# A decoder layer: where attention's parameters and the experts' second weights are loaded, and one table of coefficients instead of two

**Profiler page.** How to read it: one execution, slowest core, us unless ns; L and a number is a source line. 1 busy time by engine, 2 the same in 40 slices (tenths; PEclk the granted TensorE clock), 3 DMA queues, 4 the chain that set the end, 5 groups by cost and what they waited for, 6 DMA issues and landing times. The chain is left out here.

```text
span 3391.0 us, 56459 instructions
## 1 busy us (share of the span) xinstructions
PE 3044.8 (90%) x16590; PEld 1689.9 (50%) x16591; DVE 2327.4 (69%) x4582; ACT 976.8 (29%) x2134; POOL 1949.1 (57%) x1967
## 2 busy tenths in 40 slices
PE   7999968999999999999949999999959999999992
PEld 6777742333333333333326666666636666666661
DVE  5888868888888888888739999999833222222326
ACT  5777740000000000000026556665621111111111
POOL 4555559888888888898724555555522222222220
PEclk9999989999999999999969999999969999999996
DMA  3555551121112112111142333333222222332326
GB/s 113 173 173 170 167 166 47 50 71 49 49 53 74 49 49 66 54 49 49 35 122 69 115 114 105 107 96 100 94 89 45 45 45 45 45 46 44 46 45 206
DMA packets 287091, 282.68 MB, mean 83 GB/s; under 512 B 73536, under 2 KB 260416, under 8 KB 282944
## 3 DMA queue, kind: packets, MB, share of 16 engines
q1 hardware_dynamic: 239552, 222.13, 21.9%
q0 software_dynamic: 25728, 34.75, 6.0%
q10 hardware_dynamic: 21760, 25.17, 2.2%
HBM read 153.64 MB, written 128.33 MB: 83 GB/s over the span
## 5 line engine op out<-in xcount | busy, mean ns | idle before, releaser
L863 PE MATMUL sc_state<-sc_z,nident 64*64 64x512 f32 x2040 | 546.9, 604 | 90.9 <-POOL sc_z L807 72.4
L807 POOL TENSOR_TENSOR sc_z<-sc_u,sc_coef 128x512 f32<-128x512 f32 x510 | 538.0, 1055 | 128.3 <-DVE sc_u L848 128.3
L863 PE MATMUL sc_state<-sc_x,ident 64*64 64x512 f32 x2048 | 553.3, 610 | 30.2 <-POOL sc_x L786 20.9
L1810 POOL DMA_INDIRECT x_d<-e_y,e_to x136 | 212.0, 1559 | 598.7 <-ACT e_y L1791 577.0
L786 POOL TENSOR_TENSOR sc_x<-sc_kv 128x512 f32<-128x512 f32 x512 | 540.0, 1055 | 13.0 <-DMA sc_kv<-kv_d 13.0
L863 PE MATMUL sc_o_p<-sc_r_prod,ident 64*64 64x512 f32 x2048 | 524.8, 589 | 0.8 <-issue 0.8
L841 DVE TENSOR_TENSOR sc_prod<-sc_state,sc_coef 128x512 f32<-128x512 f32 x510 | 352.2, 691 | 212.1 <-PE sc_state L863 197.5
L1825 DVE COPY e_h_t<-e_ht_p 128x512 f32<-128x512 f32 x136 | 94.1, 692 | 418.3 <-PE e_ht_p L1756 418.3
L863 PEld LDWEIGHTS sc_state<-sc_z,nident 64*64 64x64 f32 x2040 | 124.6, 131 | 488.1 <-issue 487.5
L933 ACT COPY sc_o<-sc_o_p 128x256 f32<-128x256 f32 x64 | 20.7, 375 | 1203.5 <-PE sc_o_p L863 1203.5
L825 DVE TENSOR_TENSOR sc_r_prod<-sc_state,sc_coef 128x512 f32<-128x512 f32 x512 | 348.8, 681 | 1.7 <-PE sc_state L863 1.7
(11 more groups left out here) (245 smaller groups left out, 5361.0 us busy)
## 6 DMA issues: line engine op xcount, KB each, us to landing
coef_d<-coef SPq DMA_DIRECT2D x64, 512.0 KB, 3.5
sc_coef<-coef_d SPq DMA_DIRECT2D x32, 1024.0 KB, 5.1
e_x<-xs_d SPq DMA_DIRECT2D x136, 128.0 KB, 2.0
kv_d<-coef SPq DMA_DIRECT2D x64, 256.0 KB, 4.3
sc_kv<-kv_d SPq DMA_DIRECT2D x64, 256.0 KB, 5.9
bg_in<-bg_d SPq DMA_DIRECT2D x32, 512.0 KB, 3.8
m_send_row<-x_d SPq DMA_DIRECT2D x64, 256.0 KB, 3.0
x_in<-in_x_dram SPq DMA_DIRECT2D x32, 256.0 KB, 4.1
```

Source lines behind the costliest of these rows:

```text
L807: pool.tensor_tensor(wide(z[:, h]), by_i(u[:, :, h]), by_j(coef[:, slot(r, B_)]), ALU.mult).then_inc(z_ok[h], 1)
L863: last = pe.matmul(dst[to * HP:(to + 1) * HP], weights[rows, row * HP:(row + 1) * HP], src[rows], start=start, stop=stop, skip_group_check ...
L1810: pool.indirect_dma_start(x2_d, bass.IndirectOffsetOnAxis(to[:, m, 0:1], 0), y[:, s], None, compute_op=ALU.add).then_inc(added, 16)
```

**Starting point.**

- median of three runs: 3392.93 us (3389.73 to 3396.79)
- the profiled execution: 3392.78 us, span 3391.0 us
- TensorE busy: 3044.8 us (90%)
- VectorE busy: 2327.4 us (69%)
- GpSimd busy: 1949.1 us (57%)
- ScalarE busy: 976.8 us (29%)
- bytes moved by DMA: 282.68 MB, mean 83 GB/s
- ScalarE waiting for the second store of a tile's coefficients, projection: 83.2 us in 30 waits
- VectorE waiting for ScalarE's exponentials, projection: 42.4 us in 31 waits
- GpSimd waiting for the recurrence's loads: 13.0 us, one wait

**Computes.**

```python
def step(S, xs):                      # recurrence, for each token in turn
    r_t, w_t, k_t, v_t, a_t, b_t = xs # six coefficients, projected from x
    sa = jnp.einsum('bhij,bhj->bhi', S, a_t)
    S = S * jnp.exp(w_t)[:, :, None, :] + sa[..., None] * b_t[:, :, None, :] + v_t[..., None] * k_t[:, :, None, :]
    o_t = jnp.einsum('bhij,bhj->bhi', S, r_t)
    return (S, o_t)
...
x = _layernorm(x + rwkv(x))           # o normalised by head, + bonus, * gate, @ W_o
x = _layernorm(x + xattn(x, ctx))     # softmax(q k^T / 4) v, @ Wo + bo
x = _layernorm(x + moe(x))            # top 2 of 8: silu(x w1) * (x w3) @ w2
```

**Modification.** Attention's twelve parameters are loaded by SyncE in the recurrence, behind its first loads, instead of at the head of attention. The experts' second weights are loaded in attention's third to sixth round, a quarter in each, instead of at its head. The six coefficients stand in one tensor, a tile is stored by one DMA instead of two, and the recurrence reads its two parts out of that tensor. All engines of attention wait for the parameters' semaphore.

```diff
-        coef_d = dram("coef_d", (B, Q, T, NC4 * G))
-        kv_d = dram("kv_d", (B, Q, T, (NC6 - NC4) * G))
+        coef_d = dram("coef_d", (B, Q, T, NC6 * G))
...
# projection
-                        act.wait_ge(stored[s], (i + 1) * 64)
+                        act.wait_ge(stored[s], (i + 1) * 32)
...
-                        for dst, part in ((coef_d, slice(0, NC4)), (kv_d, slice(NC4, NC6))):
-                            sp.dma_start(dst[bass.ds(b, 1), :, t * P:(t + 1) * P].rearrange("o q t f -> t (o q) f"),
-                                         coef[:, s, t, :, part].rearrange("p q n g -> p q (n g)")).then_inc(stored[s], 16)
+                        sp.dma_start(coef_d[bass.ds(b, 1), :, t * P:(t + 1) * P].rearrange("o q t f -> t (o q) f"),
+                                     coef[:, s, t].rearrange("p q n g -> p q (n g)")).then_inc(stored[s], 16)
...
# recurrence
-        coef_v = coef_d.rearrange("b q t f -> (b q) t f")
-        kv_v = kv_d.rearrange("b q t f -> (b q) t f")
+        coef_v = coef_d[:, :, :, 0:NC4 * G].rearrange("b q t f -> (b q) t f")
+        kv_v = coef_d[:, :, :, NC4 * G:].rearrange("b q t f -> (b q) t f")
...
                 others(0)
+                for dst, src in loads:
+                    sp.dma_start(dst, src, allow_slow_non_contiguous=True).then_inc(s_params, 16)
                 with sp.Fori(1, NBK // 2) as i:
...
# attention
             def _(sp):
-                for dst, src in loads:
-                    sp.dma_start(dst, src, allow_slow_non_contiguous=True).then_inc(S["wld"], 16)
                 w2_v = d["L0_ffn_moe_w2"].rearrange("e (m p) n -> p (e m) n", p=P)
-                for n in range(4):
+
+                def others(n):
                     part = slice(n * (NE * MD // P // 4), (n + 1) * (NE * MD // P // 4))
                     sp.dma_start(w2[:, part], w2_v[:, part]).then_inc(s_w2, 16)
-                sp.dma_start(xs_d[NE * CAP:], zero[:]).then_inc(padded_ok, 16)
-                sp.wait_ge(S["wld"], 16 * len(loads))
-                sp.sem_inc(S["wload"], 1)
...
                                      bg_d[bass.ds(j * T, T)].rearrange("(t p) f -> p t f", p=P)).then_inc(S["ld_bg"], 16)
+                    if isinstance(j, int) and 2 <= j < 6:
+                        others(j - 2)
+                    if isinstance(j, int) and j == 5:
+                        sp.dma_start(xs_d[NE * CAP:], zero[:]).then_inc(padded_ok, 16)
                 rounds(sp, load)
...
             def _(pe):
-                pe.wait_ge(S["wload"], 1)
+                pe.wait_ge(s_params, 16 * n_params)
```

More of the change, by code:

```diff
@@ L70, in decoder_kernel @@
         s_w13 = nc.alloc_semaphore("s_w13")
+        s_params = nc.alloc_semaphore("s_params")
         zero = sb("zero", [P, RW])
@@ L75, in decoder_kernel @@
         mark = nc.snapshot_sems()
-        project(nc, d, ident, coef_d, kv_d, bg_d)
+        project(nc, d, ident, coef_d, bg_d)
         reuse_semaphores(nc, mark)
-        scan(nc, d, ident, nident, coef_d, kv_d, o_d, w13, s_w13)
+        params, loads = attend_params(nc, ctx, d)
+        scan(nc, d, ident, nident, coef_d, o_d, w13, s_w13, loads, s_params)
         w2 = sb("w2", [P, NE * (MD // P), C])
@@ L83, in decoder_kernel @@
         mark = nc.snapshot_sems()
-        attend(nc, d, ident, zero, ids, o_d, bg_d, x2_d, xs_d, w2, s_w2, pair_experts, tile_rows)
+        attend(nc, d, params, s_params, len(loads), ident, zero, ids, o_d, bg_d, x2_d, xs_d, w2, s_w2, pair_experts, tile_rows)
         reuse_semaphores(nc, mark)
@@ L119, in _, with project @@
             sp.wait_ge(s_spare, 16)
-def project(nc, d, ident, coef_d, kv_d, bg_d):
+def project(nc, d, ident, coef_d, bg_d):
     ctx = ExitStack()
@@ L480, in _ @@
                 for s in range(2):
-                    sp.wait_ge(stored[s], 64 * (B // 2 + 1))
-                    for done in (g_st[s], bonus_st[s]):
+                    for done in (stored[s], g_st[s], bonus_st[s]):
                         sp.wait_ge(done, 32 * (B // 2 + 1))
@@ L489, in _ @@
                 for s in range(2):
-                    dve.sem_inc(stored[s], 64)
+                    dve.sem_inc(stored[s], 32)
                     dve.sem_inc(g_st[s], 32)
@@ L582, in rows @@
                     if prev:
-                        dve.wait_ge(stored[1 - s], (i + s) * 64)
+                        dve.wait_ge(stored[1 - s], (i + s) * 32)
                         unit_keys(b - 1, 1 - s)
@@ L683, in _, with attend_params, sb, row @@
                 batches(pool, rows)
-def scan(nc, d, ident, nident, coef_d, kv_d, o_d, w13, s_w13):
+def attend_params(nc, ctx, d):
+    def sb(name, shape):
+        return ctx.enter_context(nc.sbuf_tensor(name, shape, F32))
+    def row(name):
+        return d[name].unsqueeze(0).broadcast_to([P, C])
+    w_o = sb("w_o", [P, CC, C])
+    w_q = sb("w_q", [P, CC, C])
+    w_k = sb("w_k", [CD, C])
+    w_v = sb("w_v", [CD, C])
+    w_xo = sb("w_xo", [P, CC, C])
+    router = sb("router", [P, CC, NE])
+    b_q = sb("b_q", [P, CC])
+    b_k = sb("b_k", [P, CC])
+    bv_row = sb("bv_row", [P, C])
+    bo_row = sb("bo_row", [P, C])
+    gw_row = sb("gw_row", [P, C])
+    gb_row = sb("gb_row", [P, C])
+    loads = [(w_o[:], d["L0_attn_W_o"].rearrange("(c p) n -> p c n", p=P)),
+             (w_q[:], d["L0_xattn_Wq"].rearrange("(c p) n -> p c n", p=P)),
+             (w_k[:], d["L0_xattn_Wk"]), (w_v[:], d["L0_xattn_Wv"]),
+             (w_xo[:], d["L0_xattn_Wo"].rearrange("(c p) n -> p c n", p=P)),
+             (router[:], d["L0_ffn_moe_router"].rearrange("(c p) n -> p c n", p=P)),
+             (bv_row[:], row("L0_xattn_bv")), (bo_row[:], row("L0_xattn_bo")),
+             (gw_row[:], row("L0_attn_gn_weight")), (gb_row[:], row("L0_attn_gn_bias")),
+             (b_q[:], d["L0_xattn_bq"].rearrange("(c p) -> p c", p=P)),
+             (b_k[:], d["L0_xattn_bk"].rearrange("(c p) -> p c", p=P))]
+    return (w_o, w_q, w_k, w_v, w_xo, router, b_q, b_k, bv_row, bo_row, gw_row, gb_row), loads
+def scan(nc, d, ident, nident, coef_d, o_d, w13, s_w13, loads, s_params):
     ctx = ExitStack()
@@ L947, in _, with attend @@
                     act.wait_ge(stored[s], 16 * (NBK // 2))
-def attend(nc, d, ident, zero, ids, o_d, bg_d, x2_d, xs_d, w2, s_w2, pair_experts, tile_rows):
+def attend(nc, d, params, s_params, n_params, ident, zero, ids, o_d, bg_d, x2_d, xs_d, w2, s_w2, pair_experts, tile_rows):
     ctx = ExitStack()
@@ L966, in attend @@
         assert HB * LKV <= 512 and 2 * HV == P and HW * HB == P
[L967 to L978, removed]
+        (w_o, w_q, w_k, w_v, w_xo, router, b_q, b_k, bv_row, bo_row, gw_row, gb_row) = params
         own = sb("own", [P, HB])
@@ L1053, in attend @@
         den_p = ps("den_p", [P, CC * T])
-        names = ("wld zeroed own wload consts ld_o ld_bg ld_x ld_ctx x2_st mu oc sq ss lv rs zz z1 z2 z3 z zt zt_ok y y1 bn1 mv1 lv1 "
+        names = ("zeroed own consts ld_o ld_bg ld_x ld_ctx x2_st mu oc sq ss lv rs zz z1 z2 z3 z zt zt_ok y y1 bn1 mv1 lv1 "
                  "rstd1 x1 x1b x1t x1t_ok q q_ok ctx ctx_ok kv k_ok v_ok k_own sc mx sub ex pt pt_ok pv lden rden at y2 y2_ok "
@@ L1068, in wait @@
                 eng.wait_ge(S[name], value)
-        def row(name):
-            return d[name].unsqueeze(0).broadcast_to([P, C])
         def flat(ap):
@@ L1090, in rounds @@
                 round_(j, j % 2, j // 2, False, j < B + 1, j < B + 2, j < B + 3, True, True)
[L1092 to L1100, removed]
         with nc.Block() as block:
@@ L1288, in _ @@
                 act.preload_act_table_set("natural_log_exp_and_others")
-                act.wait_ge(S["wload"], 1)
+                act.wait_ge(s_params, 16 * n_params)
                 act.wait_ge(S["consts"], 2)
@@ L1393, in _ @@
                 dve.wait_ge(m_const, 6)
-                dve.wait_ge(S["wload"], 1)
+                dve.wait_ge(s_params, 16 * n_params)
                 def choose_first(k):
@@ L1615, in _ @@
                 pool.wait_ge(S["consts"], 2)
-                pool.wait_ge(S["wload"], 1)
+                pool.wait_ge(s_params, 16 * n_params)
                 def send(k):
```

**After the run.** The kernel now needs 1.1% less time.

The changed kernel takes 3353.93 us (3349.73 to 3356.35, four executions) against 3391.33 us (3388.44 to 3396.79, four executions of the kernel before), a ratio of 0.9887 with a 95% interval of 0.9869 to 0.9904: 37.4 us less. The profiled execution's span is 3352.8 us against 3391.0 us, 38.2 us less, and its trace can be cut at the same instructions as that of before: the recurrence's first outer product, SyncE's first instruction in attention, VectorE's first and last reduction of the recurrence's output, and the experts' first tile. The last four columns are the experiments further down.

A forecast was written before the change was run, and what follows sets the result against it. The prediction took attention's start as bound by the parameters' loads and the projection's loop as closed by its stores. Its terms, 20 + 15 - 2 - 1, gave 32 us less: 3361 us, 3335 to 3376 in 8 of 10 cases.

The forecast's parts named there:

- Attention's start: At attention's head: the first load of the recurrence's output becomes SyncE's first instruction, so VectorE's first reduction begins 20 us sooner.
- The projection: In the projection's 30 rounds: a faster store saves an estimated 0.5 us a round, 15 us in all.
- The step that time taken off the store shortens the round by as much: In the projection, stores close the loop: time off a store's landing is worth itself, up to about 1.3 us a round.
- The 0.5 us itself: In the projection: estimated saving per round from longer rows and two issues fewer, with bytes filling most of the 6.8 us.
- two reasons given for a faster store: In the projection: rows of 1,536 bytes instead of 1,024 and 512, and two issues fewer; together 0.5 us a round.
- The bound of 1.3 us a round: In the projection: VectorE idles 1.30 us for ScalarE, capping the store's gain at 39 us over 30 rounds.
- The first load of the recurrence: At the recurrence's start: strided rows slow its loads, but only the first is not hidden; cost 1 to 2 us.
- The strongest way to the other side: In the recurrence: strided reads take four times 5.9 us, cost 124 us against 35 gained, 3482 us; slower: 0.03.
- The second weights beside attention's other loads: In four attention rounds: 1 MB each shares the queue with attention's loads, costing 0 to 3 us.
- the two gains: In the sum: 20 us at attention's start and 15 us in the projection.
- the two costs: In the sum: 2 us for the recurrence's first strided load and 1 us for second weights sharing attention's queue.

**Why the prediction held, and where its terms were off.**

The prediction was 32 us less, 3361 us with a range of 3335 to 3376; measured were 37.4 us less, 3353.93 us. The main cause of the gain is attention's start: the first load of the recurrence's output no longer stands behind 4 MB of the experts' second weights and twelve parameter loads, and VectorE's first reduction of it begins 3.5 us after the stage's start instead of 23.9. With the loads moved alone the kernel took 3372.3 us, 20.6 us less than before.

- Attention's start, forecast at 20 us: 20.4 us in the trace. The forecast called the start bound by the parameters' loads, with the second weights behind them in the queue. With the second weights and the store of zeros put back at the head and the parameters left in the recurrence, the start took 16.7 us: 13.2 us of the 20.4 were theirs, and 7.2 us the parameters'.
- The projection, forecast at 0.5 us a round and 15 us: 0.48 us in one pair of rounds, 13.7 us over the stage; with the merged table and store alone the kernel took 3378.7 us, 14.2 us less. The step that time taken off the store shortens the round by as much held. The 0.5 us itself was an estimate that no row priced, so that the size came out is luck in part. Of the two reasons given for a faster store, longer rows and fewer issues, only the first showed: with two DMAs for each tile but rows of 1,536 bytes the projection took 480.2 us, no more than the 481.5 us with one. Longer rows came with one tensor in place of two in every run, so the two are not told apart. The DMA engines were busy throughout the burst either way and moved 357 GB/s instead of 320. The bound of 1.3 us a round, 39 us in all, was too high: in that variant, with 0.6 us off the store, VectorE's wait for ScalarE was gone from the round that was read, and a wait of 1.09 us for TensorE stood in its place.
- The first load of the recurrence, forecast to cost 1 to 2 us because nothing hides it, and put at 2 in the sum: GpSimd's wait for it was 13.1 us instead of 13.0, and over the six kernels profiled (before, after and four variants between them) it lay between 12.3 and 13.6 us, at 13.0 and 13.2 where the rows were not strided. This term of the sum was mis-sized; no cost showed. All later loads land 0.5 to 0.6 us later and are hidden, as forecast; the recurrence takes 1208.1 us as before. The strongest way to the other side, strided reads four times as slow, did not come about: 6.5 us instead of 5.9.
- The second weights beside attention's other loads, forecast at 0 to 3 us and put at 1: from the first to the last reduction of the recurrence's output it was 687.8 us against 688.0. Over the six kernels this stretch took 687.8 to 690.2 us, with the second weights in the rounds (687.8, 689.0, 690.2) or at the head (688.0, 690.0, 690.2), so no cost shows.
- Not in the sum: 4.1 us in attention's tail. There TensorE's granted clock falls from 1.00 to half as the work thins out; the 25 us in which it falls had a mean of 0.77 before and 1.00 after. No trace shows a path by which the moved loads or the merged store do this: with the store merged alone the mean was 0.71 and the tail 113.0 us, longer than before, and with the whole change but each store cut in two it was 0.71 and 113.1 us. Why the clock falls earlier in some kernels was not tested, so the cause of these 4.1 us stays open.
- The sum: of the 38.2 us between the profiled executions the two gains made 34.1 (forecast 35), the two costs nothing that shows (forecast 3), and the tail 4.1, which no term named. The gain beyond the forecast is in these last two.

**What to carry to other kernels.**

At a stage's head, look at what the issuing engine has to issue before the first load that anyone waits for: here 16 us of issues stood ahead of a load of which all engines were short, and bytes that are only needed a stage later slowed its landing as well. Where a store closes a loop and the DMA engines are busy throughout, try longer rows before fewer DMAs: here rows of 1,536 bytes instead of 1,024 and 512 shortened the round by 0.48 us, and twice as many DMAs of the same rows did not lengthen it. Lay the table out for the side that waits, and let the side that has slack read it in pieces. Differences of a few microseconds should be placed by stage before they are credited to a change: 6 us of tail came and went with TensorE's clock.

**What the runs showed that was not expected.**

Cutting each store in two at the same row length did not slow it: between keys and copy it was 6.15 us (306.99 to 313.14) against 6.30 us with one. And the same drain of attention's pipeline took 107.0 to 113.1 us over six kernels (before, after and four variants between them), in step with the mean granted clock of one stretch of 25 us, 1.00 to 0.71. The Trainium skill ("TensorE: Matmul & The Clock Gate", "Part 1: The HAM clock gate (the "warmup" mystery)") says of the clock's rise at a kernel's start that it varies from run to run of one kernel; the six tails here show that a fall can come at different points of the same work. A trace is on record for one execution of each kernel, but the mean granted clock of the whole span for all of them: in seven executions the kernel before went from 3390.57 us at 0.972 to 3397.42 us at 0.969, the slower the lower the clock (in some of the other kernels the order is looser). An estimate from the windows: 0.71 instead of 1.00 in 25 us of 3,391 takes 0.002 off that mean, as much as lies between executions of one kernel. The changed kernel's profiled execution has the highest clock of its four (0.976, the others 0.974 and 0.975), so its tail of 107.0 us need not be that of the others.
